# Self-attention pipeline: the small head products of two pairs in one run, plain products in a bank of their own

### What is the reference?

```python
x = x + xattn(layernorm(x), ctx)          # its last product is in the changed stage
a = layernorm(x)
Q, K, V = a@Wq + bq, a@Wk + bk, a@Wv + bv # 8 heads of 32
qq, kq = Q@Wc2q + bc2q, K@Wc2q + bc2q     # 8 values a head
fid = (qq @ kq.T) / max(|qq| |kq|, 1e-8)
qw = fid * (1 + 0.1 * sin(pi * fid))
cw = Q @ K.T / sqrt(32)                   # the "plain" products
probs = softmax(0.5 * qw + 0.5 * cw)
att = (probs @ V) @ Wo + bo               # "weigh", then "output"
x1 = layernorm(a + att) * g1 + beta1
qm = (x1 @ W1 + b1) @ Wm + bm             # folded into one product, "qubits"
```

### What does the change do?

`plain` gets `plain_ps` alone; `output` and the qubit products share `u_qm_ps`. TensorE's loop puts the four pieces of `weigh` (pair i-3) and of `plain` (pair i-1) in one run, a piece of each in turn, behind `norms`; the large products around the old places of the pieces then follow each other directly. `turn_v1` moves ahead of `norms`. The waits follow the banks, and ScalarE and VectorE get other orders.

```diff
-        u_plain_ps = bank(pb, "u_plain_ps")
-        qm_ps = bank(pb, "qm_ps")
+        plain_ps = bank(pb, "plain_ps")
+        u_qm_ps = bank(pb, "u_qm_ps")
...
                 def plain(i, r):
                     if r:
                         pe.wait_ge(s["plain_sum"], 4 * i + r)
-                    elif i >= 2:
-                        pe.wait_ge(s["u_out"], i - 1)
+                    elif i:
+                        pe.wait_ge(s["logit_out"], i)
...
                 def output(i):
                     pe.wait_ge(s["att_out"], 2 * (i + 1))
-                    pe.wait_ge(s["logit_out"], min(i + 2, N2))
+                    if i:
+                        pe.wait_ge(s["qm_out"], i)
+                    else:
+                        pe.wait_ge(s["fold_out"], 4)
...
                 def qubits(i):
                     pe.wait_ge(s["v_t_out"], i + 1)
-                    if i:
-                        pe.wait_ge(s["qm_out"], i)
-                    else:
-                        pe.wait_ge(s["fold_out"], 4)
+                    pe.wait_ge(s["u_out"], i + 1)
...  (TensorE)
                     if in_range(i):
                         turn_an(i)
-                    if in_range(i - 3):
-                        weigh(i - 3, 0)
                     if in_range(i - 1):
                         to_qubits(i - 1, 0)
-                    if in_range(i - 3):
-                        weigh(i - 3, 1)
-                    if in_range(i - 1):
                         to_qubits(i - 1, 1)
-                    if in_range(i - 3):
-                        weigh(i - 3, 2)
                     if in_range(i):
                         attend(i, 0)
-                    if in_range(i - 3):
-                        weigh(i - 3, 3)
-                    if in_range(i):
                         attend(i, 1)
+                    if in_range(i - 4):
+                        turn_v1(i - 4)
                     if in_range(i - 1):
                         norms(i - 1)
-                    if in_range(i - 4):
-                        turn_v1(i - 4)
+                    for part in range(4):
+                        if in_range(i - 3):
+                            weigh(i - 3, part)
+                        if in_range(i - 1):
+                            plain(i - 1, part)
                     if in_range(i - 1):
                         dots(i - 1, 0)
                     if in_range(i - 4):
                         qubits(i - 4)
                     if in_range(i - 1):
                         dots(i - 1, 1)
+                    if i == 0:
+                        fold()
                     if in_range(i - 3):
                         output(i - 3)
-                    if i == 0:
-                        fold()
                     if in_range(i):
                         turn_a(i)
                     if in_range(i - 1):
                         spread_norms(i - 1)
-                        plain(i - 1, 0)
                     if in_range(i):
                         keys(i, 0)
-                    if in_range(i - 1):
-                        plain(i - 1, 1)
-                    if in_range(i):
                         keys(i, 1)
-                    if in_range(i - 1):
-                        plain(i - 1, 2)
-                    if in_range(i):
                         queries(i, 0)
-                    if in_range(i - 1):
-                        plain(i - 1, 3)
-                    if in_range(i):
                         queries(i, 1)
                         values(i)
...  (ScalarE)
-                    if in_range(i - 3):
-                        att_out(i - 3)
                     if in_range(i - 2):
                         exp(i - 2)
                     if in_range(i - 4):
                         v1_out(i - 4)
                     if in_range(i - 1):
                         roots(i - 1)
+                    if in_range(i - 3):
+                        att_out(i - 3)
                     if in_range(i):
                         a_out(i)
+                        keys_out(i)
                     if in_range(i - 1):
                         curve(i - 1)
                     if in_range(i):
-                        keys_out(i)
                         queries_out(i)
...  (VectorE)
                     if in_range(i - 2):
                         finish(i - 2)
                         maxima(i - 2)
+                        lessen(i - 2)
                     if in_range(i - 1):
                         spread_keys(i - 1)
-                    if in_range(i - 2):
-                        lessen(i - 2)
...
                         totals(i - 2)
                     if i == 0:
                         fold_out()
+                    if in_range(i - 2):
+                        probabilities(i - 2)
                     if in_range(i):
                         normalise(i)
                     if in_range(i - 1):
                         inverse_norms(i - 1)
                         spread_out(i - 1)
+                    if in_range(i - 2):
+                        turn_probs(i - 2)
+                    if in_range(i - 4):
+                        qubits_kept(i - 4)
                     if in_range(i - 3):
                         residual2(i - 3)
-                    if in_range(i - 2):
-                        probabilities(i - 2)
                     if in_range(i - 1):
                         scale(i - 1)
                         fidelity(i - 1)
-                    if in_range(i - 2):
-                        turn_probs(i - 2)
                     if in_range(i - 3):
                         statistics2(i - 3)
-                    if in_range(i - 4):
-                        qubits_kept(i - 4)
                     if in_range(i - 3):
                         normalise2(i - 3)
```

More of the change, by code:

```diff
@@ L715, in fold @@
                         for f in range(FC):
-                            nc.tensor.matmul(qm_ps[:, NQ * k:NQ * (k + 1)], folds["w1_t"][:, f, P * k:P * (k + 1)], folds["wm"][:, f, :],
+                            nc.tensor.matmul(u_qm_ps[:, NQ * k:NQ * (k + 1)], folds["w1_t"][:, f, P * k:P * (k + 1)], folds["wm"][:, f, :],
                                              start=(f == 0), stop=(f == FC - 1))
                     for f in range(FC):
-                        nc.tensor.matmul(qm_ps[:, 16:16 + NQ], folds["b1"][:, f, :], folds["wm"][:, f, :], start=(f == 0), stop=(f == FC - 1))
+                        nc.tensor.matmul(u_qm_ps[:, 16:16 + NQ], folds["b1"][:, f, :], folds["wm"][:, f, :], start=(f == 0), stop=(f == FC - 1))
                     for f in range(FC):
-                        mm = nc.tensor.matmul(qm_ps[:, 256:512], folds["wqo_t"][:, f, :], folds["w2"][:, f, :], start=(f == 0), stop=(f == FC - 1))
+                        mm = nc.tensor.matmul(u_qm_ps[:, 256:512], folds["wqo_t"][:, f, :], folds["w2"][:, f, :], start=(f == 0), stop=(f == FC - 1))
                     mm.then_inc(s["folded"], 1)
@@ L821, in plain @@
                                 at, now = D * j + S * (4 * m + r), slice(P * j + S * b, P * j + S * (b + 1))
-                                mm = nc.tensor.matmul(u_plain_ps[32 * b:32 * b + 32, at:at + S], qk[rows, i % 2, m, 0, now], qk[rows, i % 2, m, 1, now],
+                                mm = nc.tensor.matmul(plain_ps[32 * b:32 * b + 32, at:at + S], qk[rows, i % 2, m, 0, now], qk[rows, i % 2, m, 1, now],
                                                       start=True, stop=True)
@@ L841, in output @@
                     pe.wait_ge(s["att_out"], 2 * (i + 1))
-                    pe.wait_ge(s["logit_out"], min(i + 2, N2))
+                    if i:
+                        pe.wait_ge(s["qm_out"], i)
+                    else:
+                        pe.wait_ge(s["fold_out"], 4)
                     for j in range(2):
                         for k in range(KT):
-                            mm = nc.tensor.matmul(u_plain_ps[:, D * j:D * (j + 1)], att_t[:, i % 2, k, P * j:P * (j + 1)], loads["wo"][:, k, :],
+                            mm = nc.tensor.matmul(u_qm_ps[:, D * j:D * (j + 1)], att_t[:, i % 2, k, P * j:P * (j + 1)], loads["wo"][:, k, :],
                                                   start=(k == 0), stop=(k == KT - 1))
@@ L857, in qubits @@
                     pe.wait_ge(s["v_t_out"], i + 1)
-                    if i:
-                        pe.wait_ge(s["qm_out"], i)
-                    else:
-                        pe.wait_ge(s["fold_out"], 4)
+                    pe.wait_ge(s["u_out"], i + 1)
                     for j in range(2):
                         for k in range(KT):
-                            mm = nc.tensor.matmul(qm_ps[:, NQ * j:NQ * (j + 1)], v_t[:, i % 2, k, P * j:P * (j + 1)], t["w_m"][:, k, :],
+                            mm = nc.tensor.matmul(u_qm_ps[:, NQ * j:NQ * (j + 1)], v_t[:, i % 2, k, P * j:P * (j + 1)], t["w_m"][:, k, :],
                                                   start=(k == 0), stop=(k == KT - 1))
@@ L1034, in fold_out @@
```

(12 more changed lines are left out.)

### Where does the old version spend its time?

One profiled execution on the slowest core, in us unless ns is written; L12 is line 12 of the kernel. 1 busy time (PEld: TensorE's weight loads), 2 busy tenths in 40 slices (PEclk: granted clock), 3 DMA queues, 4 the chain that ended last, 5 costly groups with the idle time before them and its releaser, 6 DMA issues.

```text
span 2176.6 us, 40807 instructions
## 1 busy us (share of the span) xinstructions
PE 1986.9 (91%) x15662; PEld 1517.2 (70%) x15712; DVE 1289.5 (59%) x3079; ACT 802.1 (37%) x1414; POOL 381.0 (18%) x665
## 2 busy tenths in 40 slices
PE   4899999679999995566999999999999999999998
PEld 3444444266666664344888888888888888888887
DVE  4778878425666663696555555555555555555554
ACT  2666666414545542343222222222222222222222
POOL 4555555001222221562000000000000000000000
PEclk9999999968999996556999999999999999999999
DMA  5444543120100100111000000000000000000002
GB/s 167 144 135 140 147 131 104 51 90 21 31 22 21 31 12 2 56 32 44 15 16 12 5 15 16 16 15 1 15 16 15 16 1 15 15 16 1 1 11 68
DMA packets 67953, 91.54 MB, mean 42 GB/s; under 512 B 10289, under 2 KB 43697, under 8 KB 67505
## 3 DMA queue, kind: packets, MB, share of 16 engines
q1 hardware_dynamic: 46256, 51.04, 7.8%
q10 hardware_dynamic: 21504, 37.88, 5.5%
HBM read 73.78 MB, written 14.73 MB: 41 GB/s over the span
## 4 chain that ended last, share of the span: by engine, by line
PE 53%; DMA 0%; issue 0%; DVE 0%; DVEq 0%
PE y_ps L1622 18%; PE gate_ps L1608 18%; PE up_ps L1608 17%; DMA raw<-in_experts 0%; DVE w_lo L1664 0%; DVE q_all L1689 0%; DVE w_hi L1660 0%; DVEq L1582 0%
## 5 line engine op out<-in xcount | busy, mean ns | idle before, releaser
L1647 ACT ACTIVATE silu<-gate_ps 128x512 f32<-128x512 f32 x272 | 162.4, 597 | 849.9 <-PE gate_ps L1608 849.9
L1673 DVE TENSOR_TENSOR h<-up_ps,silu 128x512 f32<-128x512 f32 x272 | 188.1, 692 | 449.7 <-PE up_ps L1608 449.7
L1622 PE MATMUL y_ps<-w_hi,h_hi 128*128 128x256 f32 x1088 | 307.6, 283 | 1.6 <-issue 1.6
L1622 PE MATMUL y_ps<-w_lo,h_hi 128*128 128x256 f32 x1088 | 307.4, 283 | 0.0
L1622 PE MATMUL y_ps<-w_hi,h_lo 128*128 128x256 f32 x1088 | 307.4, 282 | 0.0
L1689 DVE SCALAR_TENSOR_TENSOR q_all<-y_ps,comb_all,q_all 128x256 f32<-128x256 f32 x544 | 238.0, 479 | 72.9 <-PE y_ps L1622 72.2
L483 DVE TENSOR_REDUCE top<-s_ps 128x1 f32<-128x257 f32 x512 | 196.2, 414 | 74.0 <-PE s_ps L233 73.6
L1622 PEld LDWEIGHTS y_ps<-w_hi,h_hi 128*128 128x128 f32 x1088 | 207.7, 191 | 7.7 <-issue 1.8
L1622 PEld LDWEIGHTS y_ps<-w_lo,h_hi 128*128 128x128 f32 x1088 | 207.4, 191 | 6.7
L1622 PEld LDWEIGHTS y_ps<-w_hi,h_lo 128*128 128x128 f32 x1088 | 208.1, 191 | 0.0
L1680 DVE TENSOR_TENSOR h_lo<-h,h_hi 128x512 fp32r<-128x512 f32 x272 | 185.3, 681 | 0.0
(11 more groups left out here) (218 smaller groups left out, 3191.0 us busy)
## 6 DMA issues: line engine op xcount, KB each, us to landing
ctx_sb<-in_ctx_t ACTq DMA_DIRECT2D x32, 1028.0 KB, 6.1
raw<-in_experts SPq DMA_DIRECT2D x17, 768.0 KB, 4.2
parts_scratch<-kv_parts SPq DMA_DIRECT2D x96, 64.5 KB
k_stack<-parts_scratch SPq DMA_DIRECT2D x64, 96.8 KB
x_sb<-in_x ACTq DMA_DIRECT2D x32, 128.0 KB, 2.2
x_c<-in_x SPq DMA_DIRECT2D x16, 256.0 KB, 2.8
x_scratch<-x SPq DMA_DIRECT2D x16, 256.0 KB, 2.2
x_f<-x_scratch SPq DMA_DIRECT2D x16, 256.0 KB, 2.7
```

The costliest lines, as they stand in the source:

```text
L1622: mm = nc.tensor.matmul(y_ps[j % 2][:, c, :], hp[:, 2 * (j % 2) + half, P * c:P * (c + 1)], wp[:, e % 2, 2, half, :], start=(i == 0), stop ...
L1647: nc.scalar.activation(silu[:, u % 2], gate_ps[u % 2][:], ACT.Silu).then_inc(s["silu_out"], 1)
L1673: nc.vector.tensor_tensor(h[:, u % 2], up_ps[u % 2][:], silu[:, u % 2], ALU.mult).then_inc(s["h_out"], 1)
```

### How fast was the old version?

| what | value |
| --- | --- |
| median of 3 runs | 2165.8 us (2164.76 to 2166.73) |
| profiled execution | 2178.45 us, span 2176.6 us |
| TensorE matmul busy in the span | 1986.9 us (91%) |
| VectorE busy | 1289.5 us (59%) |
| ScalarE busy | 802.1 us (37%) |
| 560 to 585 us: TensorE / VectorE / ScalarE busy | 24.48 / 17.10 / 12.71 us of 25 |
| granted TensorE clock in this stretch and the next | 1.00, 0.93 |

### What happened to the run time?

The kernel now needs 1.7% more time.

The changed kernel takes 2203.7 us (median, 2201.6 to 2204.9) where the kernel before takes 2166.3 us: 1.0172 times as long, 95% interval 1.0154 to 1.0189. It is 1.7% slower. The runs further down were timed beside the kernel before at a median of 2170.8 us, and their ratios go by that.

The account below looks back on a forecast made before the run. TensorE was the bound at 21.17 us a round; savings to about 19.8 us, less a new 1 us wait, were put at net 0.4 to 0.8 us in some 15 rounds, about 10 us: 2156 us, range 2136 to 2172.

Parts of the forecast that it names:

- Joining the large products saves time: TensorE's round: three joins save 0.7 us, qubit products and dropped short waits maybe 0.6 us, from 21.17 to about 19.8 us.
- the gain of a join: On TensorE, joining two groups of four large products into one run of eight saves about 0.25 us.
- Eight small pieces in a row cost what they cost one by one: On TensorE, the sixteen small products of a piece keep their cost when the pieces are gathered.
- The new wait for the qubit bank: TensorE's output product waits 1 us: VectorE empties the shared bank after about 9.7 us, TensorE arrives after about 8.7 us.
- The clock: Short-column work and new wait lower TensorE's clock every round: about 1.7 us in 8 more rounds, 2171 us; slower 0.19.

### Why was the prediction wrong?

The prediction was 2156 us, faster than before; the kernel took 2203.7 us, 1.7% slower. The main cause: 512 small instructions (matmuls and weight loads of the 32x32 products) now follow each other, TensorE uses up a block of 256 of them in 1.15 us, and the next block comes too late. TensorE stands still for it 2.4 us in a mean full round, and the granted clock falls to 0.50 for 9.1 us a round instead of 2.3, in or behind that spell in eleven of twelve rounds and 0.3 us ahead of it in the other. With the run split in two by the attention products, and the qubit bank emptied earlier so that no second wait takes the place, the kernel took 2157.5 us, 0.6% faster than before (0.9936 times the 2170.8 us of the kernel before timed beside it, interval 0.9911 to 0.9960), with rounds of 21.6 instead of 25.0 us.

- **Joining the large products saves time: right, and under-sized.** Forecast was 1.4 us a round, from 21.2 (0.4 us of it idle) to 19.8 us. By lengths, idle time and clock of twelve rounds, work at full clock fell from 20.7 to 18.4 us, 2.3 us. Two terms were too small. The small pieces were to keep their cost, but in turn with pieces of the other kind one starts every 0.28 to 0.29 us, where before one took 0.38 us (648.54 to 648.92). And the gain of a join, 0.25 us, set the modelled length of the values product, 1.89 us, against twice 1.07 us from start to start; from start to start that product takes 1.73 us (633.05 to 634.78), which makes 0.41 us. Two lines of TensorE's timeline before:

```profile
634.78 0.60 PE L729 MATMUL turn_ps<-ident,q_all 128*128 128x128 f32 x4
648.54 0.45 PE L822 MATMUL u_plain_ps<-qk 32*32 32x32 f32 x32
```

- **Eight small pieces in a row cost what they cost one by one, with no idle time between their instructions: this step failed.** The sixteen small products of a piece were to keep their cost, and the sum of 19.8 us had no term for the supply of instructions; it was made from rows in which each small piece is followed by a large product. In a row the pieces' own work got cheaper, but TensorE idles 2.48 us a round instead of 0.43. In the changed kernel's trace the long idle spells begin at whole multiples of 256 recorded instructions, most of them within a piece, with no wait in the program there, and a 16 KB packet of the instruction queue starts near the beginning of each. Moving the store and load of x some 12 us away from the spell took only some 0.5 us a round off it, so the data traffic is a small part of its cause.
- **The new wait for the qubit bank, 1 us: the mechanism is real, but hidden.** In the changed kernel TensorE never waited for it; VectorE waited 2.2 us for TensorE instead. Emptying the bank earlier changed nothing there (1.0154 against 1.0172 times the kernel before, with intervals that overlap). Once the run was split, the wait came out, at 2.1 to 2.8 us in nine of twelve rounds (1.0 to 1.5 us in the others), more than twice the forecast. Both of its terms were off: counted from the end of the products to qubits in a round of that trace (668.74), TensorE was ready for the output product after 8.0 us instead of 8.7, and VectorE had emptied the bank after 10.7 us instead of 9.7. The forecast's own sum does not close either: 1.4 us saved less 1 us of wait leaves 0.4 us a round, and the 0.8 us that it names beside that, and the 10 us in all, have no term behind them. Of two delays in one place, one had hidden the other: with the run split alone the kernel was still 0.5% slower than before (1.0052), with the bank emptied earlier as well 0.6% faster.
- **The clock: named as the strongest way to be slower, and priced too low.** The prediction gave a spell in every round at 2171 us. The spells did come in every round, but for 6.8 or 10.2 us instead of 3.4 or 6.8 in some rounds: an estimated 3.0 us a round more, where the prediction had 1.7 us in 8 rounds. Both suspected causes bring it down. An idle spell does: 2.2 us of it put into the kernel before, with no small run, gave 12 spells in 12 rounds instead of 6. So does the stretch of norms, small products and dots alone: with weigh and plain in two runs the clock fell in every round too, 0.7 to 3.2 us before the one longer wait of the round began, when TensorE had idled 0.3 us in three pieces of 0.10 us. With the run split and the bank emptied earlier it still fell in every round, for 3.4 us in eight of them. The Trainium skill, "TensorE: Matmul & The Clock Gate", section "Part 1: The HAM clock gate", has two rates only, 1.2 and 2.4 GHz, set by how busy the engine has lately been. The traces agree as to the rates: every granted spell in them is at 0.50 or 1.00.

In the twelve full rounds this makes 25.02 - 22.27 = 2.75 us: 2.05 of idle time and 3.0 of clock, less 2.3 of work. In the second and third round, in which the weigh pieces are still missing and the run has 256 small instructions, the changed kernel is the faster one, with 18.07 us instead of 21.77 and 19.73 instead of 24.32. That is not saved work, which at full clock differs by 0.9 us at most: it idles less there (0.4 and 1.5 us instead of 2.6 and 3.0) and has less half clock (6.8 us each instead of 10.2 and 13.7). What stays open is how the low stretch and the idle spell share the clock's loss in the changed kernel, which has both.

### What carries over to other kernels?

Tiny matmuls are many instructions in little time: before gathering them in one run, count the instructions in a row and ask how long the engine takes for them against how long a block of instructions takes to arrive. Here 256 in 1.15 us was too fast, and the same 512 with 3.3 us of large products in the middle left only four spells, of at most 1.25 us, in twelve rounds. When an idle spell has been found, look for a second wait that it hides, by what the other engine was waiting for at that time; take both away in one kernel before judging the idea. A saving that makes a quiet stretch longer on TensorE is to be priced with the half clock behind it.

### What did the runs show of the hardware?

- By the counts of the trace TensorE's instructions come in blocks of 256 (16 KB). When small products used up a block in 1.15 us, the engine stood still 1.7 to 3.0 us, and in 13 of 15 cases went on 2.2 to 2.7 us after the start of a packet of that size on the instruction queue. The Trainium skill, "Runtime: NRT & Kernel Launch", section "Instruction fetch mechanics", tells of 16 KiB blocks of 256 instructions, and the trace agrees; it also calls this fetch hidden behind the pace of issue, and there the measurement differs: 238 instructions in 1 us were too fast for it.
- With weigh and plain in two runs, the granted clock fell in each of twelve rounds with no idle spell of TensorE above 0.10 us in the norms, small products and dots ahead of the fall.
- VectorE's subtraction `less`, which reads two operands from SBUF, took 1.55 us where a GpSimd addition of 1.27 us ran beside it (14 rounds of the changed kernel), and 0.69 us in the two rounds in which GpSimd was idle at that time. The spread of the norms did the same: 1.6 us beside a GpSimd addition in 15 rounds, 0.69 us in the one without. VectorE's timeline in the changed kernel:

```profile
657.28 1.55 DVE L1105 TENSOR_TENSOR less<-logit,top_c 128x512 f32<-128x512 f32 x1
```

and GpSimd's:

```profile
657.01 1.27 POOL L698 TENSOR_TENSOR q_all<-ug,beta_c 128x512 f32<-128x512 f32 x1
```

It ends 0.55 us after the addition does (658.83 and 658.28), as if it had waited for it. The delay cost nothing in the round of the split run near 668 us: `less` took 1.55 us there too, and VectorE waited 1.26 us for TensorE behind the operation that follows it. The Trainium skill, "SBUF — State Buffer", section "SBUF: two separate sides", says that the two engines exclude each other when VectorE reads two inputs from SBUF and GpSimd reads SBUF as well; the trace agrees.
